# Wv.Wo projection in three float32r products of split operands, with the rising decay moved to the queries

**Profile.** One profiled execution on the slowest core, in us unless ns is written; L12 is line 12 of the kernel. 1 busy time (PEld: TensorE's weight loads), 2 busy tenths in 40 slices (PEclk: granted clock), 3 DMA queues, 4 the chain that ended last, 5 costly groups with the idle time before them and its releaser, 6 DMA issues.

```text
span 98.5 us, 1581 instructions
## 1 busy us (share of the span) xinstructions
PE 92.2 (94%) x540; PEld 75.6 (77%) x540; DVE 74.3 (75%) x173; ACT 54.0 (55%) x98; POOL 54.8 (56%) x85
## 2 busy tenths in 40 slices
PE   3978989999999999999999999999999999999960
PEld 3967579876998589858987798769985898688840
DVE  0686669968898769966996889687996695679940
ACT  3454777472757287636745374727672775357200
POOL 3071897569654965396558855696539663405000
PEclk9999999999999999999999999999999999999999
DMA  2964330000710054003600090006000410020003
GB/s 62 316 235 169 133 124 0 7 0 0 254 69 0 0 161 169 0 0 114 209 0 0 9 306 11 0 0 213 0 0 0 137 76 7 0 87 22 0 7 107
DMA packets 4617, 7.39 MB, mean 75 GB/s; under 512 B 512, under 2 KB 1792, under 8 KB 4608
## 3 DMA queue, kind: packets, MB, share of 16 engines
q1 hardware_dynamic: 4032, 6.75, 20.7%
q10 hardware_dynamic: 576, 0.53, 1.8%
HBM read 5.18 MB, written 2.10 MB: 74 GB/s over the span
## 4 chain that ended last, share of the span: by engine, by line
PE 82%; DVE 5%; DMA 4%; ACT 3%; issue 2%; SPq 1%
PE ps_a L524 7%; PE ps_o L502 7%; PE ps_z L536 6%; PE ps_o L481 6%; PE ps_o L484 5%; PE ps_a L533 5%; PE ps_z L551 5%; DMA ffn_int<-in_ffn_w 4%; PE ps_t L452 4%; PE ps_g L484 3%; PE ps_g L481 3%; PE ps_u L484 3%; PE ps_u L481 3%; PE ps_t L521 3%; PE ps_q L481 2%
## 5 line engine op out<-in xcount | busy, mean ns | idle before, releaser
L228 POOL TENSOR_TENSOR h_lo<-h,h_hi 128x512 fp32r<-128x512 f32 x22 | 28.5, 1294 | 27.4 <-ACT h_hi L273 27.4
L357 DVE SCALAR_TENSOR_TENSOR silu_g<-ps_g,sig_g 128x512 f32<-128x512 f32 x16 | 11.0, 686 | 7.8 <-ACT sig_g L269 7.8
L273 ACT CAST h_hi<-h 128x512 fp32r<-128x512 f32 x24 | 14.7, 613 | 1.2 <-DVE h L363 1.2
L223 POOL TENSOR_SCALAR xn<-xt,minus_mean,rstd 128x128 f32<-128x128 f32 x28 | 12.1, 448 | 1.2 <-issue 1.0
L269 ACT ACTIVATE sig_g<-ps_g 128x512 f32<-128x512 f32 x16 | 9.6, 598 | 5.8 <-PE ps_g L484 5.8
L269 ACT ACTIVATE sig_g<-ps_q 128x512 f32<-128x512 f32 x8 | 4.8, 598 | 13.2 <-PE ps_q L484 13.2
L481 PE MATMUL ps_o<-h_lo,ffn_hi 128*128 128x512 f32 (+1 forms) x24 | 11.4, 473 | 0.0
L363 DVE SCALAR_TENSOR_TENSOR h<-ps_u,silu_g 128x512 f32<-128x512 f32 x16 | 11.0, 686 | 0.3
L261 ACT ACTIVATE qT<-ps_q,qk_f 128x512 f32<-128x512 f32 x8 | 5.5, 688 | 9.3 <-PE ps_q L471 8.7
L334 DVE BATCH_NORM_STATS2 stats<-xt 128x6 f32<-128x128 f32 x32 | 6.9, 277 | 3.2 <-DMA xt<-in_x_tok 3.2
L484 PE MATMUL ps_o<-h_hi,ffn_hi 128*128 128x512 f32 (+1 forms) x24 | 9.2, 382 | 0.0
(11 more groups left out here) (98 smaller groups left out, 212.6 us busy)
## 6 DMA issues: line engine op xcount, KB each, us to landing
xf<-in_x_feat SPq DMA_DIRECT2D x8, 256.0 KB, 2.9
xt<-in_x_tok SPq DMA_DIRECT2D x7, 256.0 KB, 2.7
out_y<-y_out SPq DMA_DIRECT2D x7, 256.0 KB, 2.1
ffn_int<-in_ffn_w SPq DMA_DIRECT2D x3, 192.0 KB, 4.1
out_y<-y_out SPq DMA_DIRECT2D x2, 128.0 KB, 2.2
qk_f<-in_qk_w ACTq DMA_DIRECT2D x1, 129.0 KB, 3.3
decay_c<-in_decay ACTq DMA_DIRECT2D x1, 128.5 KB, 4.5
xt<-in_x_tok ACTq DMA_DIRECT2D x1, 128.0 KB, 2.7
```

The source lines that it names most:

```text
L223: nc.gpsimd.tensor_scalar(xn[p][:, n], xt[b][:, n], minus_mean[p][:, n:n + 1], rstd[p][:, n:n + 1], ALU.add, ALU.mult).then_inc(xn_ready[b ...
L228: nc.gpsimd.tensor_tensor(h_lo[:, c], h[:, c], h_hi[:, c].bitcast(F32), ALU.subtract).then_inc(h_lo_ready[c], 1)
L273: nc.scalar.copy(h_hi[:, c], h[:, c]).then_inc(h_hi_ready, 1)
L357: nc.vector.scalar_tensor_tensor(silu_g[:, c], gate_bank[c][:], SCALE, sig_g[:, c], ALU.mult, ALU.mult).then_inc(silu_ready, 1)
```

**Starting point.**

- median of 3 runs: 100.47 us (100.33 to 101.05)
- the profiled execution's own time: 100.29 us
- its span in the profile: 98.5 us
- TensorE matmul busy: 92.2 us, 94%
- VectorE busy: 74.3 us, 75%
- ScalarE busy: 54.0 us, 55%
- GpSimd busy: 54.8 us, 56%
- granted TensorE clock: 1.0 of full speed

**Task.**

```python
x = L0_attn_x                         # (8, 512, 128)
xn = _layernorm(x)
# attention branch, blocks of 128 tokens, DECAY = 0.99
v = xn @ Wv * (1 - DECAY); k = sigmoid(xn @ Wk + bk); q = sigmoid(xn @ Wq + bq)
a = einsum('bntd,bnsd->bnts', q, k) * decays            # tril(DECAY ** (i - j))
y = einsum('bnts,bnsv->bntv', a, v)
kv_blk = einsum('bntd,bntv->bndv', k, v * decays[127, :, None])
kv = einsum('nm,bmdv->bndv', block_decays, shifted(kv_blk))
y2 = einsum('bntd,bndv->bntv', q, kv) * decays[:, :1]   # DECAY ** i
attn = (y + y2) @ Wo
# feed-forward branch, dequantized int32 weights
ffn = (silu(xn @ wg.T) * (xn @ wu.T)) @ wd.T
out = x + attn + ffn
```

**Change tried.** The rising decay is multiplied into the sigmoid of the queries on VectorE (`decayed_q`, SBUF to SBUF), and no longer into z. z is taken from PSUM in a high part by ScalarE (`high_z`) and a low part by VectorE (`low_z`, which takes `scale_z`'s place), Wv.Wo is split once in the same way, and `project` makes three float32r products in place of a float32 one. ScalarE's rounding of the third chunk stands ahead of the next item's queries' sigmoid. TensorE waits for both parts of Wv.Wo ahead of the loop.

```diff
@@ -258,7 +266,7 @@
 
             def sigmoid_q(b):
                 act.wait_ge(q_psum_ready, b + 1)
-                nc.scalar.activation(qT[b % 2][:], ps_q[:], ACT.Sigmoid, bias=bq_c).then_inc(q_ready, 1)
+                nc.scalar.activation(q_sig[b % 2][:], ps_q[:], ACT.Sigmoid, bias=bq_c).then_inc(q_sig_ready, 1)
 
             def sigmoid_k(b):
                 act.wait_ge(k_psum_ready, b + 1)
@@ -280,6 +288,10 @@
             def copy_kv(b):
                 act.wait_ge(kv_psum_ready, b + 1)
                 nc.scalar.mul(kv[:].rearrange("p n e -> p (n e)"), ps_a[:, 0:LB * P], BLOCK_DECAY).then_inc(kv_ready, 1)
+
+            def high_z(b):
+                act.wait_ge(z_psum_ready, b + 1)
+                nc.scalar.copy(z_hi[:], ps_z[:]).then_inc(z_hi_ready, 1)
 
             def high_ffn(m):
                 act.wait_ge(ffn_loaded[m], 16)
@@ -304,6 +316,8 @@
             float_ffn(2)
             act.wait_ge(vo_psum_ready, 1)
             nc.scalar.mul(wvo[:], ps_o[:, 0:P], 1.0 - DECAY).then_inc(wvo_ready, 1)
+            act.wait_ge(wvo_ready, 1)
+            nc.scalar.copy(wvo_hi[:], wvo[:]).then_inc(wvo_hi_ready, 1)
             sigmoid_q(0)
             sigmoid_k(0)
             act.wait_ge(decay_loaded, 16)
@@ -317,11 +331,11 @@
                     copy_xT(b + 1)
                 round_h(b, 1)
                 copy_kv(b)
+                round_h(b, 2)
                 if b + 1 < B:
                     sigmoid_q(b + 1)
-                round_h(b, 2)
-                if b + 1 < B:
                     sigmoid_k(b + 1)
+                high_z(b)
 
         @block.vector
         def _(dve):
@@ -376,10 +390,15 @@
                 nc.vector.scalar_tensor_tensor(state[:, 1], state[:, 0], BLOCK_DECAY, kv[:, 2],
                                                ALU.mult, ALU.add).then_inc(state_ready, 1)
 
-            def scale_z(b):
-                dve.wait_ge(z_psum_ready, b + 1)
-                nc.vector.tensor_tensor(z[:].rearrange("p (n t) -> p n t", n=NB),
-                                        ps_z[:].rearrange("p (n t) -> p n t", n=NB), rise, ALU.mult).then_inc(z_ready, 1)
+            def decayed_q(b):
+                dve.wait_ge(q_sig_ready, b + 1)
+                nc.vector.tensor_tensor(qT[b % 2][:].rearrange("p (n t) -> p n t", n=NB),
+                                        q_sig[b % 2][:].rearrange("p (n t) -> p n t", n=NB),
+                                        rise, ALU.mult).then_inc(q_ready, 1)
+
+            def low_z(b):
+                dve.wait_ge(z_hi_ready, b + 1)
+                nc.vector.tensor_tensor(z_lo[:], ps_z[:], z_hi[:].bitcast(F32), ALU.subtract).then_inc(z_lo_ready, 1)
 
             def low_h(b, c):
                 dve.wait_ge(h_hi_ready, b * NH + c + 1)
@@ -415,7 +434,10 @@
             subtract_xT(0)
             norm_stats(1)
             norm_aggregate(1)
+            dve.wait_ge(wvo_hi_ready, 1)
+            nc.vector.tensor_tensor(wvo_lo[:], wvo[:], wvo_hi[:].bitcast(F32), ALU.subtract).then_inc(wvo_lo_ready, 1)
             dve.wait_ge(decay_loaded, 16)
+            decayed_q(0)
             for b in range(B):
                 silu(b, 0)
                 gated(b, 0)
@@ -431,12 +453,14 @@
                     low_h(b, 1)
                 gated(b, 2)
                 sum_state(b)
+                if b + 1 < B:
+                    decayed_q(b + 1)
                 if b + 2 < B:
                     norm_stats(b + 2)
                     norm_aggregate(b + 2)
                 if b == B - 1:
                     low_h(b, 2)
-                scale_z(b)
+                low_z(b)
             for i, cols in enumerate(HALVES):
                 residual(B - 1, out_bank[i], cols, B + i)
 
@@ -497,15 +521,19 @@
                         weight_product(bank, 2, c, h_hi[:, c, cols], h_lo[:, c, cols], cols, start=start, stop=False)
 
                 def project(b, parts):
-                    pe.wait_ge(z_ready, b + 1)
+                    pe.wait_ge(z_hi_ready, b + 1)
                     for bank, cols in parts:
-                        nc.tensor.matmul(bank[:, cols], wvo[:], z[:, cols], start=False, stop=True).then_inc(out_psum_ready, 1)
+                        nc.tensor.matmul(bank[:, cols], wvo_lo[:], z_hi[:, cols], start=False, stop=False)
+                        nc.tensor.matmul(bank[:, cols], wvo_hi[:], z_hi[:, cols], start=False, stop=False)
+                        pe.wait_ge(z_lo_ready, b + 1)
+                        nc.tensor.matmul(bank[:, cols], wvo_hi[:], z_lo[:, cols], start=False, stop=True).then_inc(out_psum_ready, 1)
 
                 query_keys_by_low(0)
                 pe.wait_ge(ffn_hi_ready, 3)
                 if with_lo:
                     pe.wait_ge(ffn_lo_ready, 3)
-                pe.wait_ge(wvo_ready, 1)
+                pe.wait_ge(wvo_hi_ready, 1)
+                pe.wait_ge(wvo_lo_ready, 1)
                 for b in range(B):
                     p, last = b % 2, b == B - 1
                     if b > 0:
```

More of the change, by code:

```diff
@@ L53, in build @@
         wvo = sb("wvo", [P, P])
+        wvo_hi = sb("wvo_hi", [P, P], F32R)
+        wvo_lo = sb("wvo_lo", [P, P], F32R)
         ffn_int = sb("ffn_int", [P, 3, HID], I32)
@@ L77, in build @@
         xT_lo = sb2("xT_lo", [P, T], F32R)
+        q_sig = sb2("q_sig", [P, T])
         qT = sb2("qT", [P, T])
@@ L83, in build @@
         state = sb("state", [P, LB - 1, P])
-        z = sb("z", [P, T])
+        z_hi = sb("z_hi", [P, T], F32R)
+        z_lo = sb("z_lo", [P, T], F32R)
         sig_g = sb("sig_g", [P, NH, T])
@@ L116, in build @@
         wvo_ready = sem("wvo_ready")
+        wvo_hi_ready = sem("wvo_hi_ready")
+        wvo_lo_ready = sem("wvo_lo_ready")
         qk_hi_ready = sem("qk_hi_ready")
@@ L136, in build @@
         k_psum_ready = sem("k_psum_ready")
+        q_sig_ready = sem("q_sig_ready")
         q_ready = sem("q_ready")
@@ L146, in build @@
         z_psum_ready = sem("z_psum_ready")
-        z_ready = sem("z_ready")
+        z_hi_ready = sem("z_hi_ready")
+        z_lo_ready = sem("z_lo_ready")
         gate_psum_ready = sem("gate_psum_ready")
```

**Forecast.** The prediction took TensorE to set the pace before the change and VectorE's longer sequence, delayed by GpSimd, to set each item after it. 100.5 + 1.6 + 0.7 + 0.1 = 102.9, lowered for slack to 102.2 us; range 99.6 to 103.4.

**Effect.** New time over old: 1.024, so slower.

The changed kernel took 103.02 us (median of 4 runs, 102.89 to 103.3) beside 100.59 us (100.33 to 101.05) for the kernel before: ratio 1.024, 95% interval 1.0195 to 1.0285. It is slower by about 2.4 us. The profiled span went from 98.5 to 101.5 us.

The account below looks back on a forecast made before the run.

Parts of the forecast that it names:

- the item time: Main loop, one item: 10.75 us against 10.52 before, 0.23 more, about +1.6 us over seven items.
- The operation that collides: VectorE's decayed queries in each item: they wait for GpSimd's third subtraction and end 2.58 us after the third gated product.
- a term taken off for slack: First items: they start with slack on VectorE, which takes back some of the loss, 102.9 to 102.2 us.
- The gain: TensorE, each item: 0.15 us from the projection's float32r passes, 0.06 from earlier rounding; together 0.21, about 1.6 in all.
- The further 0.06 us per item: Third chunk on TensorE: rounding before the queries' sigmoid removes the 0.06 us late start at 53.36.
- the 1.3 forecast: Third chunk of h: rounding it before the queries' sigmoid brings its low part 1.3 us forward.
- The kind of loss: VectorE operations reading and writing only SBUF wait for GpSimd: state update 0.80 us beside it, 0.28 with it idle.
- nine operations of 0.69 us: VectorE, each item: these follow z's low part, which ends at T+4.54, making 10.75 us per item.
- The other side: Main loop: decayed queries do not wait for GpSimd, TensorE stays the pace; -1.6 + 0.5 gives 99.4 us; over 1% faster: 0.13.
- The start: Before the loop's products: TensorE waits for Wv.Wo's low part, second product pair moves from 12.66 to 13.35, +0.7 us.
- The end: Kernel's end: high then low part of z cost about what the shorter passes return, +0.1 us.
- The sum: Whole kernel: 100.5 + 1.6 + 0.7 + 0.1 = 102.9 us, then 102.2 after slack on VectorE.

**Why the kernel came out slower as forecast, and which steps of the forecast failed.**

**The main cause.** The change is slower because ScalarE rounds the third chunk of h earlier. GpSimd's third subtraction then starts 0.02 us before VectorE's second state update, and the update takes 1.41 us instead of 0.29. TensorE waits for it in each of seven items: its last z product starts 0.44 us late, the product behind it 0.54 us late. With this order alone put into the kernel before, the time went from 100.42 to 102.98 us; with this order alone taken out of the changed kernel, it was 100.4 us, level with the kernel before. An item is 10.75 us with it and 10.35 us without. Seven times 0.40 are 2.8 us, against 2.6 us between the two times.

**The forecast and the outcome.** The forecast was 102.2 us, 1.7 us above the kernel before, in a range from 99.6 to 103.4 us; measured were 103.02 us, 2.4 us above. The direction and the item time were right. The operation that collides was wrong, and so was a term taken off for slack.

**The gain.** The prediction read 0.85 us for the float32 projection and 0.71 us for three float32r passes. The trace after has 0.70 us. With the old order put back an item fell from 10.52 to 10.35 us, the 0.15 us forecast for the projection and little more. The further 0.06 us per item that was hoped from the earlier rounding was too small: the late start of the third down product was 0.06 us, but the way from the pass ahead of it to the projection fell by 0.17 us, from 0.87 to 0.70. The low part came 1.36 us earlier, as good as the 1.3 forecast. Seven items of 0.21 us are 1.5 us, not the 1.6 of the prediction.

**The kind of loss was right.** The prediction said that a VectorE operation on SBUF tensors waits for a running GpSimd operation, from the first state update: 0.80 us under GpSimd, 0.28 us without. All runs agree. The second state update took 1.40 us when GpSimd had started 0.02 us ahead, ending 0.15 us after GpSimd. When GpSimd was held until the second state was written, the decayed queries, 0.43 us behind its start, took 1.39 us, ending 0.54 us after it. The Trainium skill, page "SBUF — State Buffer", section "Who interferes with whom", states this rule: an operation of VectorE with two SBUF inputs and a GpSimd operation that reads SBUF exclude each other for the whole instruction, and the one that is issued first holds the other up. The traces agree in three ways: 1.41 us against 0.29 us for the same update, 0.69 us for an operation with one input in PSUM that began 0.09 us after GpSimd, and 0.87 us for four statistics, which have one SBUF input, beside GpSimd. They also show the other direction, in the kernel after:

```profile
12.49 0.68 DVE L395 TENSOR_TENSOR qT<-q_sig,decay_c 128x512 f32<-128x512 f32 x1
...
12.60 0.63 POOL L220 TENSOR_SCALAR minus_mean<-mean_var 128x4 f32<-128x4 f32 x1
...
55.79 0.19 POOL L220 TENSOR_SCALAR minus_mean<-mean_var 128x4 f32<-128x4 f32 x1
```

VectorE started first, and GpSimd's small operation took 0.63 us instead of 0.19. "For the whole instruction" is not quite so in the records: the held operations end 0.15 us after GpSimd, less than the 0.29 or 0.69 us that they take alone, and with the old order put back a subtraction of GpSimd started 0.14 us before the end of the decayed queries and took 1.30 us, as ever.

**The wrong step: which operation collides.** The prediction gave the state updates no time between the third gated product (VectorE's write of h's third chunk) and the decayed queries. It let the decayed queries wait for GpSimd, ending 2.58 us after that product, with TensorE waiting for z's low part at the projection. In the trace the second state update does the waiting. The decayed queries come after GpSimd has ended, take 0.68 us and end 2.77 us after the product. TensorE waits at the last z product, not at the projection. The order of start was in reach: the third subtraction was forecast at 0.73 us after the gated product, and the second update started 0.75 us after it in the kernel before. It had been read only beside the GpSimd operation ahead of it, not beside the one that the change moves towards it.

**Why 10.75 us came out: partly luck.** Either collision makes VectorE late by a good part of one subtraction, and z's low part ends 4.54 us after the third gated product in the trace, as forecast. With GpSimd held until the second state was written, so that the decayed queries collided in its place, an item again took 10.75 us. So the figure was right by a neighbouring path. Sparing the state update alone does not bring the time back: that kernel took 102.35 us. Errors also cancelled: the decayed queries ended 0.19 us later than forecast, and z's low part did not, as it starts before the records of the aggregates end. Likewise it counted nine operations of 0.69 us without a break behind z's low part, 6.21 us. The trace has 6.22 us there (56.12 to 62.34), but VectorE idles 0.36 us of it, waiting for TensorE's scores ahead of the mask multiplication, and operations that follow each other without a wait start only about 0.61 us apart.

**VectorE is not the pace by itself.** The chain that ended last runs through VectorE and TensorE:

```profile
49.68 0.59 ACT xT_hi L265
...
50.90 0.68 DVE h L377
51.58 0.73 DVE state L387
...
52.34 1.42 DVE state L390
...
53.80 0.49 PE ps_z L579 x2
54.29 0.24 PE ps_o L505
```

These rows are the chain of the kernel after in order of time (start us, us, what): from VectorE's third gated product over both state updates to TensorE, which then has no break until the scores.

**The other side.** The prediction's way to a faster kernel was that the decayed queries do not wait for GpSimd, for 99.4 us. They did not wait in the changed kernel, and it was slower all the same, by the state update. With the old order put back neither waited, and the time was 100.4 us. That sum also added only 0.5 us to the gain, where the main sum has 0.8 for start and end.

**The start.** Forecast +0.7 us, read +0.73 us: from TensorE's first query product to the first mask multiplication 6.40 us against 5.67. It is the low part of Wv.Wo, which took 0.92 us and ended 0.15 us after a subtraction of GpSimd, and TensorE's wait of 0.99 us for it. With TensorE's waits for Wv.Wo moved from ahead of the loop to the projection the start was 6.02 us; there TensorE waits for the first decayed queries instead. On the kernel with the old order put back that edit gave 99.91 us against 100.39 us for the kernel before.

**The end.** Forecast +0.1 us; from the last mask multiplication to the last residual's end it is 7.17 us against 7.13.

**The sum.** 1.6 (items) + 0.7 (start) + 0.04 (end) = 2.4 us, measured 103.02 - 100.59 = 2.43 us. The prediction's own sum was 102.9; it then took 0.7 us off for slack on VectorE in the first items, and that step was wrong: the mask multiplications of the first two items are already 10.74 us apart. That the sum meets the medians so well is in part chance, as two stretches are not in it. TensorE's first query product came 0.27 us later than before (9.68 against 9.41); it moved between 9.41 and 9.91 over the kernels that were run. The time behind the last residual was 3.0 us instead of 2.7, and moved between 2.3 and 3.2. So the two profiled spans are 3.0 us apart. What moves these two stretches stays open.

**What to carry to other kernels.**

When an operation is moved earlier, ask which engine it releases, and lay that engine's next operation over every VectorE operation with two SBUF inputs near it, not only over the new ones. A VectorE operation whose busy time grows while its shape stays the same is a wait that the list of waits does not show; compare the mean ns of the same line in both profiles first. Where such a collision can't be avoided, let the operation start first whose result is waited for, and price what the other one then delays: with GpSimd held until the decayed queries were written, the kernel took 101.89 us instead of 103.02, but an item had a new wait of 0.27 us for GpSimd's low part, and the old order of ScalarE was better still at 100.4 us.

**What the runs showed of the hardware.**

- GpSimd's start 0.02 us ahead was enough for 1.12 us: GpSimd at 52.32, VectorE at 52.34, and the update took 1.41 us instead of 0.29. In all seven items where both ran, it went the same way. In the other direction the decayed queries of item 0 started 0.11 us ahead of a small GpSimd operation, which took 0.63 us instead of 0.19.
- A wait of TensorE cost more than the late start that the profile shows: after the last z product, 0.44 us late, the next product was 0.54 us late.
- The kernel before already paid one such collision per item: its first state update took 0.80 us in seven items and 0.28 us in the last, without TensorE waiting for it.
- A float32 projection of 512 columns took 0.85 us, three float32r passes 0.70 us: 0.15 us or 18% less on TensorE. With ScalarE's old order put back an item fell by 0.17 us, 1.2 us in seven items. The start took 0.7 us of it back, and the measured ratio is 0.9992 (0.9972 to 1.0011). The remaining 0.4 us are not explained; in the profile of that run TensorE's first query product is 0.37 us later than in the kernel before.
